# Vision tower: attention keys and queries projected once and doubled through DRAM, in 32-row slices

### What is the reference?

```python
# layer 0 attention: 64 images, 197 tokens, width 192, 12 heads of 16
qkv = x @ W_qkv + b_qkv
attn = softmax(einsum('bhnd,bhmd->bhnm', q, k) * 192 ** -0.5)
out = einsum('bhnm,bhmd->bhnd', attn, v) @ W_out + b_out
# layer 1 attention: keys and values of 196 context tokens, the same for all images, appended
xt = concatenate([x, sc_token]); attn = softmax(q @ k.T * 16 ** -0.5)
out = (attn @ v)[:, :197] @ W_proj + b_proj
h = layernorm(h + out)
```

### Which lines change?

Both attention stages are written anew. The projection weights hold a group's keys in 64 columns and its queries in the other 64, so that one set of matmuls makes both. Their high and low halves are written to DRAM with six transfers an image and read back with one, as the arrays `K1`, `K2`, `Q1`, `Q2`, in which a head has 32 rows. Head masks are gone: scores and maxima are matmuls over the 32 rows of one head. A maxima job makes four maxima (two heads in two banks, times two groups, token tiles or key sets) which one reduction takes; a scores job makes four heads in four banks, both key tiles, for two exponentials. PSUM is four shared banks and one set of four for scores. Inputs of the projections are split on GpSimd before their transpose, in float16; the norm's last step moves from VectorE to GpSimd. The patch loads move from SyncE's queue to ScalarE's. The order of every engine is written out in a table, with the number of images that each job runs ahead. The other stages are not changed. The diff, cut:

```diff
+ORDER = {
+    0: {
+        "PE": ("pv1-1 kq1+1 kq0+1 pv2-1 max5+0 v+0 neg+0 div1-1 div0-1 sc0+0 max0+1 tok1+2 max1+1 tok0+2 oT-1 max2+1 "
+               "sc1+0 pv0+0 max3+1 oproj-1 xT+2 sc2+0 max4+1 kq2+2"),
+        "ACT": ("high2+1 high1+1 high0+1 oc1-1 phigh+2 oc2-1 vc+0 ex0+0 os-1 ex1+0 oc0+0 xs+2 ex2+0"),
+        "DVE": ("dv1-1 dv0-1 maxr0+1 maxr1+1 tokr1+2 tokr0+2 maxr2+1 maxr3+1 rr-1 st-1 maxr4+1 spread-1 low2+2 low1+2 "
+                "low0+2 maxr5+1 qm+1"),
+        "POOL": ("plow+2 osplit-1 xsplit+2 xres+1 norm-1"),
+        "SP": ("wr+2 rd+2 store-1"),
+    },
+    1: {
+        "PE": ("neg+0 max1+1 div1-1 sc0+0 max2+1 div0-1 v+1 max5+1 sc1+0 max0+1 max4+1 oT-1 sc2+0 max11+1 pv0+0 "
+               "max6+1 sc3+0 max3+1 oproj-1 xT+2 max7+1 sc4+0 kq1+2 max8+1 kq0+2 sc5+0 max9+1 pv1+0 max10+1 pv2+0"),
+        "ACT": ("os-1 oc0+0 ex3+0 xs+2 ex4+0 high1+2 high0+2 ex5+0 oc1+0 oc2+0 ex0+1 vc+2 ex1+1 ex2+1"),
+        "DVE": ("dv1-1 maxr2+1 dv0-1 maxr5+1 maxr0+1 maxr4+1 maxr11+1 maxr6+1 maxr3+1 rr-1 maxr7+1 maxr8+1 low1+2 "
+                "low0+2 maxr9+1 st-1 maxr10+1 spread-1 qm+1 maxr1+2"),
+        "POOL": ("gather+2 xsplit+2 xres+1 norm-1 osplit+0"),
+        "SP": ("wr+2 rd+2 store-1"),
+    },
+}
+
...
-    probs = [sb(n_(f"p{i}"), [P, HG, NT], F32) for i in range(2)]
+    probs = [[sb(n_(f"p{i}{kt}"), [P, HG, NT], F32) for kt in range(2)] for i in range(SETS)]
...
+    S = pb(n_("S"), [P, HG, 512], F32)
+    F = pb(n_("F"), [P, FB, 512], F32)
...
+    def max_job(n):
+
+        if L0:
+            return ("both", n // 2, n % 2) if n < 4 else ("third", None, n - 4)
+        return n // 4, n // 2 % 2, n % 2
...
+    def rows_of(k, which, array, second):
+
+        return kq_d[k, which, :, array, :].rearrange("(h r) c -> h r c", r=32)[:, HD * second:HD * second + HD, :]
...
+            def write_out(k, signal):
+                sp.dma_start(rows_of(k, 0, 0, False), flat(hi)[0:64, :]).then_inc(signal, 16)
+                sp.dma_start(rows_of(k, 0, 1, False), flat(hi)[0:64, :]).then_inc(signal, 16)
+                sp.dma_start(rows_of(k, 1, 0, False), flat(hi)[64:P, :]).then_inc(signal, 16)
+                sp.dma_start(rows_of(k, 1, 0, True), flat(hi)[64:P, :]).then_inc(signal, 16)
+                sp.dma_start(rows_of(k, 0, 0, True), flat(lo)[0:64, :]).then_inc(signal, 16)
+                sp.dma_start(rows_of(k, 1, 1, False), flat(lo)[64:P, :]).then_inc(signal, 16)
...
+            def body(kind, idx, img, k):
+                if kind == "wr":
+                    sp.wait_ge(done["low"], last("low", img))
+                    if not L0 and isinstance(img, int) and img == 1:
+                        sp.wait_ge(ctx_in, 16)
+                    write_out(k, spread_out)
+                elif kind == "rd":
+                    sp.wait_ge(spread_out, WRITES * img + WRITES)
+                    if isinstance(img, int) and img < 2:
+                        sp.wait_ge(constk_stored, 64)
+                    else:
+                        sp.wait_ge(done["sc"], last("sc", img - 2))
+                    sp.dma_start(kq[k][:, :, :].rearrange("p (w a) c -> p w (a c)", w=2),
+                                 kq_d[k].rearrange("w p a c -> p w (a c)")).then_inc(brought, 16)
...
+            def scores(u, img, k):
+                if u == 0:
+                    pe.wait_ge(done["qm"], nth("qm", 0, img))
+                wait(pe, done["ex"], img * U + u)
+                g = u // BG
+                own = L0 or u % 2 == 0
+                for kt, (k0, m) in enumerate(token_tiles(NT if own else NSC)):
+                    for keys, queries in ((K1, Q1), (K2, Q2)):
+                        for h in range(HG):
+                            ks = part(kq[k], keys, heads_of(h), g, k0, m) if own else \
+                                part(kqs, 0 if keys == K1 else 1, heads_of(h), g, k0, m)
+                            ins = nc.tensor.matmul(S[0:m, h, kt * NT:kt * NT + NT], ks,
+                                                   part(kq[k], queries, heads_of(h), g, 0, NT), start=kt == 0 and keys == K1,
+                                                   stop=keys == K2, skip_group_check=True)
+                return ins
...
+            def maxima(n, k):
+                which, tt, pr = max_job(n)
+                keys = lambda h, g: part(kq[k], K1, heads_of(h), g, 0, NT)
+                if which == "third":
+                    out = bank_pair(n, P, 2 * NT)
+                    for slot, (t0, m) in enumerate(qtiles):
+                        for hh in range(2):
+                            h = 2 * pr + hh
+                            ins = nc.tensor.matmul(out[:, hh, slot * NT:slot * NT + NT],
+                                                   part(kq[k], Q1, heads_of(h), 2, t0, P), keys(h, 2), start=True, stop=True)
+                    return ins
+                t0, m = qtiles[tt]
+                if which == "both":
+                    out = bank_pair(n, m, 2 * NT)
+                    for g in range(2):
+                        for hh in range(2):
+                            h = 2 * pr + hh
+                            ins = nc.tensor.matmul(out[:, hh, g * NT:g * NT + NT],
+                                                   part(kq[k], Q1, heads_of(h), g, t0, m), keys(h, g), start=True, stop=True)
+                    return ins
+                out = bank_pair(n, m, NKEYS)
+                for own in (True, False):
+                    for hh in range(2):
+                        h = 2 * pr + hh
+                        ins = nc.tensor.matmul(out[:, hh, 0:NT] if own else out[:, hh, NT:NKEYS],
+                                               part(kq[k], Q1, heads_of(h), which, t0, m),
+                                               keys(h, which) if own else part(kqs, 0, heads_of(h), which, 0, NSC),
+                                               start=True, stop=True)
+                return ins
+
...
-                        ka, kb = (k1[i], k2[i]) if src == "own" else (k1s, k2s)
-                        if n % NK == 0 and pr == 0:
-                            pe.wait_ge(job_read, nth(t, ("nmaxT", g)))
-                        wait(pe, probs_ready, 2 * (t * SLOTS + n) - 1 + pr)
-                        keys = slice(kt * P, kt * P + m)
-                        for hh in range(2):
-                            h = 2 * pr + hh
-                            nc.tensor.matmul(S[pr][0:m, hh, :], ka[:, g, h, keys], q1[i][:, g, :],
-                                             start=hh == 0, stop=False, skip_group_check=True)
-                            ins = nc.tensor.matmul(S[pr][0:m, hh, :], kb[:, g, h, keys], q2[i][:, g, :],
-                                                   start=False, stop=True, skip_group_check=True)
...
-                        nc.scalar.activation(probs[n % 2][0:m, 2 * pr:2 * pr + 2, :], S[pr][0:m, :, :], ACT.Exp,
-                                             scale=scale).then_inc(probs_ready, 1)
...
-            def mask_keys(g, t, kd1, kd2, ntok):
-                pool.wait_ge(job_read, nth(t, ("K", g)))
-                for h in range(HG):
-                    pool.tensor_tensor(kd1[:, g, h, 0:ntok], khl[:, g, 0:ntok],
-                                       masks[:, C_HEAD + h:C_HEAD + h + 1].broadcast_to([P, ntok]), ALU.mult)
-                    ins = pool.tensor_scalar(kd2[:, g, h, 0:ntok], khl[:, g, 0:ntok],
-                                             masks[:, C_HEADHI + h:C_HEADHI + h + 1],
-                                             masks[:, C_HEADONE + h:C_HEADONE + h + 1], ALU.mult, ALU.add)
-                ins.then_inc(k_ready, 1)
...
+            def split(dst, src, high_ready, n):
+                settled(AT_SPLIT)
+                pool.tensor_copy(dst[:, :, 0:E], src[:, :, 0:E]).then_inc(high_ready, 1)
+                pool.wait_ge(high_ready, n)
+                return pool.tensor_tensor(dst[:, :, E:2 * E], src[:, :, 0:E], dst[:, :, 0:E], ALU.subtract)
...
+                if kind == "ex":
+                    act.wait_ge(done["sc"], nth("sc", idx, img))
+                    g = idx // BG
+                    before = img * NG + g - 2
+                    wait(act, done["pv"], before + 1)
+                    own = L0 or idx % 2 == 0
+                    for kt, (k0, m) in enumerate(token_tiles(NT if own else NSC)):
+                        ins = nc.scalar.activation(probs[(k * U + idx) % SETS][kt][0:m, :, :],
+                                                   S[0:m, :, kt * NT:kt * NT + NT], ACT.Exp, scale=scale)
...
+                elif kind == "maxr":
+                    dve.wait_ge(done["max"], nth("max", idx, img))
+                    if turns["maxr"][0] == idx:
+                        wait(dve, done["neg"], nth("neg", 0, img - 1))
+                    which, tt, pr = max_job(idx)
+                    if which == "both":
+                        m = qtiles[tt][1]
+                        src = bank_pair(idx, m, 2 * NT).rearrange("p h (s t) -> p h s t", s=2)
```

(219 more changed lines are left out.)

719 lines of the change are left out of this document (297 added, 422 removed).

### What did one profiled run look like?

One profiled execution on the slowest core, in us unless ns is written; L12 is line 12 of the kernel. 1 busy time (PEld: TensorE's weight loads), 2 busy tenths in 40 slices (PEclk: granted clock), 3 DMA queues, 4 the chain that ended last, 5 costly groups with the idle time before them and its releaser, 6 DMA issues. The chain is left out here.

```text
span 4032.1 us, 130940 instructions
## 1 busy us (share of the span) xinstructions
PE 3755.4 (93%) x41389; PEld 2923.8 (73%) x41390; DVE 3043.7 (75%) x9139; ACT 2381.4 (59%) x5152; POOL 2447.3 (61%) x4232
## 2 busy tenths in 40 slices
PE   4999999999998869997899999999999999978887
PEld 3777777777776867775677777777777777756666
DVE  4777777777777436665688888888888888868888
ACT  3565555555556226665566666666666666655655
POOL 4888888888886542222666666666666666623332
PEclk9999999999999559999899999999999999999999
DMA  3111111111110552222000000000000000011111
GB/s 143 38 43 39 38 38 38 40 42 38 38 38 24 163 137 70 70 70 61 13 14 14 14 14 14 14 14 14 14 14 14 14 14 14 13 31 53 50 48 50
DMA packets 181225, 163.60 MB, mean 41 GB/s; under 512 B 70622, under 2 KB 165441, under 8 KB 180641
## 3 DMA queue, kind: packets, MB, share of 16 engines
q1 hardware_dynamic: 153246, 131.14, 11.2%
q0 software_dynamic: 14992, 25.98, 2.1%
q10 hardware_dynamic: 12915, 5.56, 0.5%
HBM read 103.51 MB, written 59.13 MB: 40 GB/s over the span
## 5 line engine op out<-in xcount | busy, mean ns | idle before, releaser
L590 ACT ACTIVATE a_p<-a_S 128x394 f32<-128x394 f32 (+2 forms) x2304 | 1124.6, 497 | 560.9 <-PE a_S L490 546.4
L661 DVE TENSOR_REDUCE a_nmax<-a_F 128x1 f16<-128x393 f32 (+3 forms) x2304 | 1210.1, 562 | 128.7 <-PE a_F L445 116.1
L761 POOL TENSOR_TENSOR a_k<-a_khl,sb_masks 128x197 f16<-128x197 f16 x1536 | 785.5, 511 | 25.6 <-DVE a_khl L637 23.8
L763 POOL TENSOR_SCALAR a_k<-a_khl,sb_masks 128x197 f16<-128x197 f16 x1536 | 775.8, 505 | 0.0
L488 PE MATMUL a_S<-a_q,a_k 128*128 128x197 f16 (+1 forms) x3072 | 648.4, 250 | 1.6
L490 PE MATMUL a_S<-a_q,a_k 128*128 128x197 f16 (+1 forms) x3072 | 642.1, 248 | 0.0
L800 POOL TENSOR_TENSOR a_rstd<-a_ve,a_mhalf 128x1 f32<-128x1 f32 (+1 forms) x256 | 138.7, 554 | 516.9 <-DVE a_ve L723 516.9
L502 PE MATMUL a_O<-a_p,a_v 128*32 128x197 f32 (+1 forms) x6144 | 415.5, 342 | 0.2 <-ACT a_p L590 0.2
L444 PE MATMUL a_F<-a_k,a_q 128*128 128x197 f16 (+1 forms) x1536 | 384.3, 257 | 5.6 <-POOL a_k L763 1.9
L53 PE MATMUL a_F<-a_xh,sb_attn_hi 128*128 128x197 f16 x1542 | 381.0, 254 | 7.9 <-DVE a_xh L631 4.5
L488 PEld LDWEIGHTS a_S<-a_q,a_k 128*128 128x128 f16 (+1 forms) x3072 | 324.1, 105 | 69.5 <-issue 39.8
(11 more groups left out here) (250 smaller groups left out, 10084.7 us busy)
## 6 DMA issues: line engine op xcount, KB each, us to landing
a_patch<-xp SPq DMA_DIRECT2D x64, 591.0 KB, 4.5
x_xtok<-grouped SPq DMA_DIRECT2D x36, 384.0 KB, 3.3
h<-a_h SPq DMA_DIRECT2D x128, 96.0 KB
grouped<-x_h SPq DMA_DIRECT2D x36, 288.0 KB, 2.3
rt_xtok<-h SPq DMA_DIRECT2D x33, 288.0 KB, 3.0
f_xtok<-h SPq DMA_DIRECT2D x33, 288.0 KB, 3.1
out<-f_h SPq DMA_DIRECT2D x33, 288.0 KB, 2.3
h<-a_h SPq DMA_DIRECT2D x128, 51.8 KB
```

What stands on the lines that cost most here:

```text
L590: nc.scalar.activation(probs[n % 2][0:m, 2 * pr:2 * pr + 2, :], S[pr][0:m, :, :], ACT.Exp, scale=scale).then_inc(probs_ready, 1)
L661: nc.vector.tensor_reduce(out=out, in_=src, op=ALU.max, axis=AX.X, negate=True).then_inc(job_read, inc)
L761: pool.tensor_tensor(kd1[:, g, h, 0:ntok], khl[:, g, 0:ntok], masks[:, C_HEAD + h:C_HEAD + h + 1].broadcast_to([P, ntok]), ALU.mult)
L763: ins = pool.tensor_scalar(kd2[:, g, h, 0:ntok], khl[:, g, 0:ntok], masks[:, C_HEADHI + h:C_HEADHI + h + 1], masks[:, C_HEADONE + h:C_HEAD ...
```

### How fast was the old version?

| | before |
|---|---|
| time, median of 3 | 4036.47 us (4034.01 to 4039.61) |
| the profiled execution's own time | 4033.93 us |
| its span | 4032.1 us |
| granted TensorE clock, mean | 0.967 |
| PE (TensorE) busy | 3755.4 us, 93% |
| DVE (VectorE) busy | 3043.7 us, 75% |
| ACT (ScalarE) busy | 2381.4 us, 59% |
| POOL (GpSimd) busy | 2447.3 us, 61% |
| DMA moved | 163.60 MB, mean 41 GB/s |

### What did the forecast say?

It took TensorE to bind both attention stages (busy 890 of 900 and 1299 of 1300 us). Savings of 64 x (5.6 + 7.7) = 851 us off 4036 gave about 3190 us, range 3030 to 3390.

### Did it help?

Run time went up by 20.7%.

The kernel after took 4871.2 us (median of 4 runs, 4867.72 to 4877.19) against 4036.27 us before: 1.207 times as long, 95% interval 1.205 to 1.209, or 835 us more. I had predicted 3190 us.

A forecast was written before the change was run, and what follows sets the result against it.

The forecast's parts named there:

- Written two images ahead, and should hide: DRAM round trip of keys and queries in both attention stages: about 1 MB an image, expected to add no time.
- TensorE falls to 14 and 16 us an image by overlapping row slices: Attention stages: fewer projection matmuls, score stream cut three quarters, maxima halved, row slices overlapping like column slices; about 14 and 16 us.
- 13.8 and 17.5 us an image in all: Whole image time in the first and second attention stage, with no engine full, against 19.4 and 25.2 us before.
- VectorE and ScalarE at 10.5 and 14, and 10.5 and 13 us an image: Attention stages: 12 double-width reductions and norm on GpSimd leave VectorE 10.5 and 14 us; 12 exponentials leave ScalarE 10.5 and 13.
- The way to the other side: Slower case, 0.03: row slices run serially, some 4 us exposed in 128 images, +510 less 170 us, about 4380 us.
- The clock, which the forecast left at full speed: TensorE in both attention stages: seen at full clock before the change; the forecast has no term for a lower clock.

### Why was the prediction wrong?

The main cause: the keys and queries of an image go out to DRAM and back in about 13 us, and the written-out order puts the first maxima of that image only a few jobs behind its projections, so TensorE stands still for the rest of it, 9.9 us in each image of attention 0 and 9.4 us in attention 1, 636 + 599 = 1235 us by the trace. With the transfers kept and only the wait taken away (the read lands in a tile that nobody uses, and later images reuse the keys and queries of the first two) the kernel took 3577 us instead of 4871, less than the 4036 us before. With four more 128-byte transfers in the round trip it took 5415 us.

- **"Written two images ahead, and should hide": this step failed.** The forecast put the round trip at nothing. I read the +2 beside the transfers in the table of jobs as a distance in time, but it only names an image. What counts is TensorE's own line: between the last projection of an image (`kq0`) and its first maxima it has seven short jobs in attention 0 and six in attention 1. In the image looked at they hid some 3 us of the trip, and TensorE waited 9.84 us of its 13.0. I had the pieces before: loads of this size landed in 4.5 us, and the writes, the read and the waits between them follow one another. Counting those jobs would have shown it.
- **That the wait hides if the order gives it distance: shown.** With nothing but the order changed, TensorE waited for the read three times in all, and the kernel took 4147 us (one run). It is not a full repair: images took 20.5 and 25.3 us, 5.9 and 3.3 us more than with the wait merely left out, and that order has waits of its own for VectorE's maxima. It was the only other order tried, so a kernel that hides the trip and beats the one before is not shown.
- **TensorE falls to 14 and 16 us an image by overlapping row slices: right in attention 0, not reached in attention 1.** The slices overlap: sixteen 32-row matmuls of 197 columns are issued in 0.35 us, against 1.4 us one by one. Without the wait, attention 0 ran at 14.6 us an image, of which TensorE was busy 13.8. In attention 1 it was busy 18.9 us of 22.0, at a mean clock of 0.83; at full clock this may be near 16, but no run shows it.
- **13.8 and 17.5 us an image in all: the first nearly right, the second 4.5 us too low.** Without the wait they were 14.6 and 22.0 us. That is 64 x 5.3 = 339 us, most of the way from 3190 to 3577, and 3577 us is still above the range of 3030 to 3390 us: the forecast was too low even without the round trip. In attention 1 the mean clock was 0.83, and TensorE waited some 1.5 us an image for the split on GpSimd, which waited for a gather from DRAM directly ahead of it. How the 4.5 us divide between clock and waits stays open.
- **VectorE and ScalarE at 10.5 and 14, and 10.5 and 13 us an image: nearly right.** By the windows of the kernel after, VectorE was busy 10.6 and 15.1 us an image and ScalarE 9.1 and 12.6 us. The reductions of twice the width took 0.98 us and the exponentials 0.82 us, where I had 0.83 for the latter.
- **The way to the other side had the right place and the wrong size.** I gave a slower kernel 3 in 100, at 4380 us, with 4 us exposed in each image and row slices one after another. The slices do overlap; the exposure alone, 9.4 to 9.9 us, was enough.
- **The clock, which the forecast left at full speed.** In the wait the granted clock falls to 0.50, and the next 6 us of matmuls run at 1.2 GHz. Filling the wait with matmuls that leave no trace in the result gave back 1.8 us an image in attention 0 and 0.4 us in attention 1, 152 us of 4871 (one run). The Trainium skill, page "TensorE: Matmul & The Clock Gate", section "Part 1: The HAM clock gate", says that the throttled state is the default and activity releases it; the trace agrees (0.50 in the idle stretch and after it, 1.00 later).

The account, then: 4036 us, less 459 us that the leaner work brings even in this order, plus 1294 us for the exposed round trip and what hangs on it, is 4871 us. Both terms come from the one run without the wait. By the periods, attention 0 became 762 us shorter (64 x 11.9), against a wait of 636 us there: the low clock behind the wait adds to it. Attention 1 became 557 us shorter (64 x 8.7), against 599 us; what took back the rest was not isolated. The periods add up to 1319 us, 25 us more than the times differ.

### What carries over to other kernels?

Before a value takes a detour through memory, add up its whole trip (issue of all writes, their landing, the read) and lay it beside the jobs that stand between producer and consumer in the order of the slowest engine; the number of images "ahead" says nothing about it. Where an engine works off its jobs in the written order, as TensorE does here, the wait for one late value also holds back the jobs that would start the next trip, so the latency is paid in every turn (here 9.4 to 9.9 us, 128 times). A mean bandwidth that looks small (here 16 to 23% of the DMA engines in the two stages) is no sign that a transfer is hidden.

### What did the runs show of the hardware that I had not expected?

- Six writes of 74 KB from one queue took 9.0 us from the first issue to the issue of the read that waited for them: each costs SyncE 0.5 us or more (3.9 us together), and the landing took 5.2 us more. The read of 591 KB took 4.0 us. The Trainium skill, page "DMA: Bandwidth & Descriptors", section "Anatomy of one DMA — SWDGE (gpsimd) path", puts most of the fixed cost of a transfer issued by GpSimd into the confirmation that the last byte has landed. These are SyncE's transfers, and no run here separates it.
- A 128-byte read from DRAM, waited for, took 1.1 to 1.3 us from its issue to the next issue, less than the 1.8 us to landing of the fastest loads in the kernel before (8.5 to 38 KB).
- Filler matmuls begun at the low clock took 9.9 us instead of 8.1 us for 96: a filler that is to keep the clock up can outlast the wait that it fills.
- In attention 1 the clock fell without the wait for the read back: with it taken away the mean was 0.83, where attention 0 had 1.00. In one turn it stood at 0.50 from 2504 to 2508 us, after TensorE had waited 2.79 us for the split on GpSimd, and at 1.00 from 2510 us. It fell again from 2520 to 2521 us (0.58, then 0.50) with TensorE at work, behind a stretch from 2518 to 2519 us in which it was busy 0.34 of 1 us.
